# Bucket totals by two digits, node counts inside the first sort, keys loaded one chunk ahead, weights loaded during the second sort

**Profiler page.** One profiled execution on the slowest core, in us unless ns is written; L12 is line 12 of the kernel. 1 busy time (PEld: TensorE's weight loads), 2 busy tenths in 40 slices (PEclk: granted clock), 3 DMA queues, 4 the chain that ended last, 5 costly groups with the idle time before them and its releaser, 6 DMA issues. The chain is left out here.

```text
span 36757.7 us, 442832 instructions
## 1 busy us (share of the span) xinstructions
PE 27737.6 (75%) x91956; PEld 15930.9 (43%) x91957; DVE 25860.5 (70%) x34107; ACT 12358.7 (34%) x38546; POOL 28300.5 (77%) x30158
## 2 busy tenths in 40 slices
PE   6333346655583333499999999999999999999999
PEld 5000014445583333344444444444444444444444
DVE  8444432222451121399999999999999999999998
ACT  0000001111200000155555555555555555555554
POOL 1776777767507767699979997999799979988997
PEclk8555556655655555599999999999999999999999
DMA  0221012221310000111111111111111111111111
GB/s 19 48 47 29 23 39 82 81 33 27 84 41 14 14 14 14 23 49 49 49 45 49 49 49 45 49 49 49 45 49 49 49 45 49 49 45 48 49 49 44
DMA packets 1452401, 1590.59 MB, mean 43 GB/s; under 512 B 953756, under 2 KB 1115535, under 8 KB 1346959
## 3 DMA queue, kind: packets, MB, share of 16 engines
q1 hardware_dynamic: 743720, 1056.16, 9.1%
q0 software_dynamic: 645120, 473.02, 7.4%
q10 hardware_dynamic: 63360, 59.50, 0.6%
HBM read 1342.34 MB, written 246.33 MB: 43 GB/s over the span
## 5 line engine op out<-in xcount | busy, mean ns | idle before, releaser
L2066 PE MATMUL l3m_p_w<-en,l3m_hid 128*128 128x512 f32 x39936 | 19534.1, 617 | 177.2 <-DVE l3m_prod L2147 101.1
L2136 DVE TENSOR_REDUCE l3m_xg<-l3m_prod 128x32 f32<-128x1056 f32 x9984 | 12423.2, 1244 | 0.3
L1957 POOL DMA_INDIRECT l3m_xg<-wide_table,l3m_mt x9984 | 9783.8, 980 | 2452.9 <-issue 1549.9
L2147 DVE TENSOR_TENSOR l3m_prod<-l3m_p_w,l3m_xg 128x704 f32<-128x704 f32 x9984 | 8827.0, 884 | 542.0 <-ACT l3m_rest L2010 541.9
L1966 POOL TENSOR_TENSOR l3m_prod<-l3m_rest,l3m_xg 128x320 f32<-128x320 f32 x9984 | 8741.6, 876 | 366.6 <-ACT l3m_rest L2010 192.5
L2066 PEld LDWEIGHTS l3m_p_w<-en,l3m_hid 128*128 128x128 f32 x39936 | 6785.0, 189 | 5141.0 <-issue 4795.3
L2010 ACT COPY l3m_rest<-l3m_p_w 128x320 f32<-128x320 f32 x9984 | 4254.7, 426 | 9434.1 <-PE l3m_p_w L2066 8033.8
L2082 PEld LDWEIGHTS l3m_p_sum<-room,l3m_apart 128*125 128x125 f32 x21120 | 3936.3, 197 | 5586.1 <-issue 5586.1
L1996 ACT ACTIVATE l3m_apart<-iota_lo,l3m_lo 128x125 f32<-128x125 f32 x9984 | 3998.6, 401 | 0.0
L2082 PE MATMUL l3m_p_sum<-room,l3m_apart 128*125 x21120 | 3318.9, 246 | 644.6 <-issue 619.9
L893 POOL DMA_INDIRECT l2a_rows<-table,l2a_mt x1664 | 1575.9, 947 | 1619.3 <-DMA l2a_mt<-dst_meta 1112.6
(11 more groups left out here) (378 smaller groups left out, 19850.9 us busy)
## 6 DMA issues: line engine op xcount, KB each, us to landing
l3m_hid<-hid_t SPq DMA_DIRECT2D x624, 1024.0 KB
l3m_xg<-wide_table,l3m_mt POOLq DMA_INDIRECT x9984
hid_t<-l_hid SPq DMA_DIRECT2D x110, 1024.0 KB, 4.0
order_src_bk<-dst_bucket SPq DMA_DIRECT2D x52, 808.0 KB
order_dst_bk<-src_bucket SPq DMA_DIRECT2D x52, 808.0 KB
l_rec<-by_dst SPq DMA_DIRECT2D x110, 272.0 KB, 2.8
l_xg<-table,l_mt POOLq DMA_INDIRECT x1760
l1a_xg<-table,l1a_mt POOLq DMA_INDIRECT x1760, 2.4
```

The lines of the kernel that those rows point to most:

```text
L1957: pool.indirect_dma_start(xg[s][:, j, 0:2 * D], None, wide_table[:, :], bass.IndirectOffsetOnAxis(ap=mt[s][:, j, 0:1].bitcast(I32), axis=0 ...
L2066: ins = pe.matmul(p_w[j % 2][:, c * 512:(c + 1) * 512], hid[s][:, j * P:(j + 1) * P], en2[:, c * 512:(c + 1) * 512], start=True, stop=True)
L2136: dve.tensor_reduce(xg[s][:, j, 2 * D:3 * D], prod[j % RING][:, :, :], AX, ALU.add).then_inc(msgs, 1)
L2147: dve.tensor_tensor(prod[j % RING][:, 0:OWN, 0:D], o_i(p_w[j % 2][:, 0:OWN * D]), state_of(s, j, OWN), ALU.mult).then_inc(used, 1)
```

**Starting point.**

| what | value |
|---|---|
| time of the profiled execution | 36,759.45 us |
| its span in the profile | 36,757.7 us |
| granted TensorE clock, mean | 0.807 |
| GpSimd busy | 28,300.5 us (77%) |
| VectorE busy | 25,860.5 us (70%) |
| first sort, GpSimd's scatters | 797.9 to 2,935.1 us |
| second sort, GpSimd's scatters | 3,014.4 to 5,147.9 us |
| L282, place compare of 16 columns, mean | 2,232 ns |
| L286, bucket compare of 16 columns, mean | 1,815 ns |
| L531, a scatter in a sort, shortest / median / longest | 954 / 958 / 2,012 ns |

**Computes.**

```python
x = _layernorm(x + _L0_gnn_ref(x, src, dst, edge_weight, ...))       # sum of x[dst]*w over src, then @ weight
x = _layernorm(x + _L1_gnn_ref(x, ..., edge_index))                  # edge MLP with two batch norms, sum over src
x = _layernorm(x + _L2_gnn_ref(x, edge_index, ...))                  # two graph convolutions; needs deg
x = _layernorm(x + _L3_gnn_ref(x, edge_attr_32, src, dst, ...))      # six steps of edge-wise 32x32 messages and a GRU

# in L2:
deg = jax.ops.segment_sum(ones, dst, num_segments=n_nodes) + 1.0
inv_sqrt = jax.lax.rsqrt(deg)
norm = inv_sqrt[src] * inv_sqrt[dst]
```

**Change tried.** The separate counting stage now finds bucket totals only, by the key's two digits (its upper part, 13 values, and its lower three bits): VectorE compares each digit with each of its values, four parts of 416 columns for either end, and TensorE multiplies high by low hits, eight columns at once, so that the wanted counts lie on the diagonal blocks of a 104 by 64 result; a masked sum folds them. The node counts move into the first sort's chunks, behind the chunk's positions, and add up in one PSUM tile. In both sorts the keys are loaded on all 128 partitions, for two chunks before the loop and then two chunks on as soon as a buffer is read. The weights are cleared by VectorE at the end of the first sort and loaded from ScalarE's queue in the second; `wih`, `whh` and `en2` lend their memory to the keys until then.

```diff
@@ -127,6 +127,11 @@
         acc_room = sb("acc_room", [LO, W + (G - 1) * D])
         ACC = acc_room[:, 0:W]
         deg = sb("deg", [LO, NB])
+        w_gates = sb("w_gates", [P, 7 * P])
+        wih, whh = w_gates[:, 0:4 * P], w_gates[:, 4 * P:7 * P]
+        dst_b16 = w_gates[:, :].bitcast(BF16)[:, 0:COLS]
+        en2 = sb("en2", [EH, D * D])
+        dst_lo16 = en2[:, :].bitcast(BF16)[:, 0:COLS]
         start_s = sb("start_s", [P, 1])
         start_d = sb("start_d", [P, 1])
         off_s = sb("off_s", [1, TILES], I32)
@@ -174,7 +179,6 @@
                     dve.memset(ones_b[:, :], 1.0)
                     dve.memset(eps_t[:, :], EPS)
                     dve.memset(acc_room[:, :], 0.0)
-                    dve.memset(deg[:, :], 0.0)
                     dve.memset(band[:, :], 0.0)
                     dve.drain()
                     dve.memset(band[:, P - P // 8:P], 1.0)
@@ -195,8 +199,7 @@
             place = ph.sb("place", [P, COLS])
             lo = [ph.sb(f"lo{k}", [P, COLS]) for k in range(2)]
             bucket = [ph.sb(f"bucket{k}", [P, COLS]) for k in range(2)]
-            lo16 = [ph.sb(f"lo16{k}", [P, COLS], BF16) for k in range(2)]
-            bucket16 = [ph.sb(f"bucket16{k}", [P, COLS], BF16) for k in range(2)]
+            bucket16 = [ph.sb("bucket16", [P, COLS], BF16), dst_b16]
             loaded, keyed, kept = ph.sem("loaded"), ph.sem("keyed"), ph.sem("kept")
             with nc.Block() as block:
                 @block.sync
@@ -245,73 +248,97 @@
                         if k == 1:
                             dve.scalar_tensor_tensor(out=place[:, :], in0=bucket[k][:, :], scalar=float(LO),
                                                      in1=lo[k][:, :], op0=ALU.mult, op1=ALU.add)
-                        dve.tensor_copy(lo16[k][:, :], lo[k][:, :])
-                        dve.drain()
+                            dve.tensor_copy(dst_lo16[:, :], lo[k][:, :])
                         dve.tensor_copy(bucket16[k][:, :], bucket[k][:, :]).then_inc(keyed, 1)
             ph.end()
 
 
-            HG = 16
-            HN = COLS // HG
-            hit_lo = [ph.sb(f"hit_lo{s}", [P, HG, LO], BF16) for s in range(2)]
-            hit_b = [[ph.sb(f"hit_b{k}{s}", [P, HG, NB], BF16) for s in range(2)] for k in range(2)]
+            HIGH, LOW = -(-NB // 8), 8
+            PER = P // HIGH // 4 * 4
+            PART = COLS // 4
+            assert PART % PER == 0
+            digit = ph.sb("digit", [P, COLS], I32)
+            high16 = [ph.sb(f"high16{k}", [P, COLS], BF16) for k in range(2)]
+            low16 = [ph.sb(f"low16{k}", [P, COLS], BF16) for k in range(2)]
+            hit_h = [ph.sb(f"hit_h{s}", [P, HIGH, PART], BF16) for s in range(2)]
+            hit_l = [ph.sb(f"hit_l{s}", [P, LOW, PART], BF16) for s in range(2)]
+            turn8 = ph.sb("turn8", [P, LOW])
+            block8 = ph.sb("block8", [P, P // LOW])
+            same8 = ph.sb("same8", [P, P])
+            picked = ph.sb("picked", [P, LOW, PER])
+            folded = ph.sb("folded", [P, LOW])
+            spread8 = ph.sb("spread8", [NB, LOW])
             total = [ph.sb(f"total{k}", [NB, 1]) for k in range(2)]
             p_deg = [ph.ps(f"p_deg{s}", [P, 512]) for s in range(2)]
             p_tot = [ph.ps(f"p_tot{s}", [P, 512]) for s in range(2)]
-            hits, counted, summed = ph.sem("hits"), ph.sem("counted"), ph.sem("summed")
+            hits, counted, fold_ok, spread_ok = (ph.sem(n) for n in ("hits", "counted", "fold_ok", "spread_ok"))
+            QH = HIGH * PER
+
+            def by_digit(t):
+                return t[:, :, :].rearrange("p d c -> p (d c)")
+
             with nc.Block() as block:
                 @block.vector
                 def _(dve):
+                    def digits(k):
+                        dve.tensor_copy(qi[:, :], bucket[k][:, :])
+                        dve.drain()
+                        dve.tensor_scalar(digit[:, :], qi[:, :], 3, None, ALU.arith_shift_right)
+                        dve.tensor_scalar(qi[:, :], qi[:, :], LOW - 1, None, ALU.bitwise_and)
+                        dve.drain()
+                        dve.tensor_copy(high16[k][:, :], digit[:, :])
+                        dve.tensor_copy(low16[k][:, :], qi[:, :])
+                        dve.drain()
+
+                    def find(n):
+                        k, s = n // 4, n % 2
+                        cols = slice(n % 4 * PART, (n % 4 + 1) * PART)
+                        if n >= 2:
+                            dve.wait_ge(counted, n - 1)
+                        for d in range(HIGH):
+                            dve.tensor_scalar(hit_h[s][:, d, :], high16[k][:, cols], float(d), None, ALU.is_equal)
+                        for d in range(LOW):
+                            ins = dve.tensor_scalar(hit_l[s][:, d, :], low16[k][:, cols], float(d), None, ALU.is_equal)
+                        ins.then_inc(hits, 1)
+
+                    digits(0)
+                    for n in range(4):
+                        find(n)
+                    digits(1)
+                    for n in range(4, 8):
+                        find(n)
+                    dve.tensor_reduce(turn8[:, :], ident[:, :].rearrange("p (n a) -> p a n", a=LOW), AX, ALU.add)
+                    dve.tensor_reduce(block8[:, :], ident[:, :].rearrange("p (n a) -> p n a", a=LOW), AX, ALU.add)
+                    dve.drain()
+                    dve.tensor_copy(same8[:, :].rearrange("p (n a) -> p n a", a=LOW),
+                                    block8[:, :, None].broadcast_to([P, P // LOW, LOW]))
+                    dve.drain()
                     for k in range(2):
-                        dve.memset(total[k][:, :], 0.0)
-                    dve.drain().then_inc(summed, 2)
...
+                        dve.wait_ge(counted, 4 * k + 4)
+                        dve.tensor_tensor(picked[0:QH, :, :], p_deg[k][0:QH, 0:LOW * PER].rearrange("p (d c) -> p d c", c=PER),
+                                          turn8[0:QH, None, 0:PER].broadcast_to([QH, LOW, PER]), ALU.mult)
+                        dve.drain()
+                        dve.tensor_reduce(folded[0:QH, :], picked[0:QH, :, :], AX, ALU.add).then_inc(fold_ok, 1)
+                        dve.wait_ge(spread_ok, k + 1)
+                        dve.tensor_tensor(spread8[:, :], p_tot[k][0:NB, 0:LOW], turn8[0:NB, :], ALU.mult)
+                        dve.drain()
+                        dve.tensor_reduce(total[k][:, :], spread8[:, :], AX, ALU.add)
+                        dve.drain()
 
                 @block.tensor
                 def _(pe):
-                    with pe.Fori(0, HN // 2) as i:
-                        for s in range(2):
...
+                    for n in range(8):
+                        k, s = n // 4, n % 2
+                        pe.wait_ge(hits, n + 1)
+                        step = PART // PER
+                        for m in range(step):
+                            ins = pe.matmul(p_deg[k][0:QH, 0:LOW * PER], by_digit(hit_h[s])[:, m::step], by_digit(hit_l[s])[:, m::step],
+                                            start=n % 4 == 0 and m == 0, stop=n % 4 == 3 and m == step - 1)
+                        ins.then_inc(counted, 1)
+                    for k in range(2):
+                        pe.wait_ge(fold_ok, k + 1)
+                        pe.matmul(p_tot[k][0:NB, 0:LOW], same8[0:QH, 0:NB], folded[0:QH, :],
+                                  start=True, stop=True).then_inc(spread_ok, 1)
             ph.end()
 
 
@@ -386,7 +413,60 @@
             ph.end()
 
 
...
+        weights = []
+        w0 = blocks("w0", D, D, 4, a["L0_gnn_weight"])
...
+                                for k, at in ((0, 0), (1, 1), (2, at_n))]))
+
+        def order(other, bucket_d, lo_d, recs, R, start, cols_of, blank_from, counts, loads):
 
             FILL = max(f for f in range(1, 64) if (cols_of - blank_from) % f == 0)
             FILLS = (cols_of - blank_from) // FILL
@@ -412,6 +492,12 @@
                 p_pos = ph.ps("p_pos", [P, 512])
                 p_zero = ph.ps("p_zero", [P, 512])
                 p_run = [ph.ps(f"p_run{s}", [P, PIECE]) for s in range(2)]
+                HG = CC // 2
+                if counts:
+                    hit_lo = [ph.sb(f"hit_lo{h}", [P, HG, LO], BF16) for h in range(2)]
+                    hit_b = [ph.sb(f"hit_b{h}", [P, HG, NB], BF16) for h in range(2)]
+                    p_deg = ph.ps("p_deg", [P, 512])
+                hits, counted, w_in = ph.sem("hits"), ph.sem("counted"), ph.sem("w_in")
                 keys_in = [ph.sem(f"keys_in{s}") for s in range(2)]
                 rec_in = [ph.sem(f"rec_in{s}") for s in range(2)]
                 sent = [ph.sem(f"sent{s}") for s in range(2)]
@@ -426,40 +512,52 @@
                     @block.sync
                     def _(sp):
 
+                        def keys(c, s):
+                            sp.dma_start(bk[s][:, :],
```

(104 more changed lines are left out.)

272 lines of the change are left out of this document (122 added, 150 removed).

**Effect.** New time over old: 0.9872, so faster.

The kernel with the change takes 36,292.96 us (median of four runs, 36,286.33 to 36,308.66), beside 36,759.85 us for the kernel before, run at the same time: a ratio of 0.9872 with a 95% interval of 0.9856 to 0.9887, 467 us less. The forecast was 36,255 us, within 36,080 to 36,420.

A forecast was written before the change was run, and what follows sets the result against it. Three stages in series: counting bound by VectorE's comparisons, sorts by GpSimd's scatters, weights by issuing loads. Savings of 555, 49 and 65 us (669) less 165 us given back, net 504: 36,255 us, range 36,080 to 36,420.

The forecast's parts named there:

- the node counts: First sort: four two-SBUF-input comparisons in each of 52 chunks delay GpSimd about 3.2 us a chunk, 165 us given back.
- the weights: Weights stage: its loads go behind the second sort's last scatters, saving 49 us with the stage's start and end.
- the counting stage: Before the sorts: 620 us of VectorE comparisons removed, an estimated 65 us in their place, 555 us saved.
- the starts: Start of each sort: 37.10 us of waiting for first keys shrinks to about 5, 65 us for two sorts.
- the price of the 416 small matmuls: New counting stage: about 48 us of matmuls, overlapping VectorE's comparisons, at the rate of the present matmuls.
- strided operands: Counting matmuls: part of the strongest way to end slower, if they take over five times the estimate.
- worst case: Whole kernel: GpSimd's full standstill together with strided matmuls over five times the estimate, near 36,800 us; slower given 0.02.
- VectorE had room in the sort: First sort: VectorE, idle 17.66 us a chunk, can take 8.1 us more of comparisons; GpSimd may not have room.
- One rival: First sort: GpSimd stands still for all 8.1 us of each chunk, 420 us given back, 36,510 us; chance 0.1.
- The other: First sort: the two-input comparisons hold up nothing, 36,090 us; chance 0.25.
- earlier key loads: Both sorts: GpSimd scatters without a gap, so earlier keys free nothing in the steady state, only at each sort's start.

The follow-up runs named there:

- all three remedies: Kernel after the change plus ramp in PSUM, keys compared in eight pieces and contiguous blocks for the counting matmuls: 35,991.22 us, 0.979 of the kernel before.

**Why the prediction was right, and where its sizes were off.**

The kernel became 467 us faster, where 504 were forecast. The main cause is that the separate counting stage, bound by VectorE's one-hot comparisons, shrank from 620 to 89 us: two digits of 13 and 8 values need 21 comparisons for each end of an edge, 42 in all, where the old form compared with 325 values (100 buckets for either end and 125 places). Each comparison is cheaper, too, 0.44 ns an element with a constant in place of 1.12 ns with a ramp; with fewer of them alone, VectorE would have needed an estimated 78 us for them in place of 31 (42 times 1,664 columns at 1.12 ns). What the stage no longer does, the node counts, went into the first sort and cost 189 us there. The rest came from earlier starts of the sorts (79.5 us) and from the weights (48 us).

The path and each mechanism were forecast rightly. That the total came out within 37 us is in part luck: the counting stage saved 24 us less than forecast and the node counts cost 24 us more, while the starts gave 14.5 us more.

Point by point:

- The forecast said that the counting stage lay fully on the path and that VectorE set its pace: right. The stage that replaces it was put at 65 us, of which matmuls and VectorE's work would each take just under 50 at the same time; it took 89. The term that was too small is the price of the 416 small matmuls, 48 us by the rate of the matmuls before. They took 77.7 us, because the loaded operand was read with neighbours 52 elements apart: 187 ns each, and 88 ns when that operand alone was made contiguous, at the same granted clock of 1.00. That made TensorE the bound of the stage. The forecast did name strided operands as a danger, at over five times the estimate; it was 1.6 times. (Its worst case, near 36,800 us, is also more than its own terms give: a full standstill and five times 48 us of matmuls come to about 36,700.)
- It said that VectorE had room in the sort for 8 us more a chunk, and that GpSimd might not: right, and this is the term that mattered. It took from single rows that a GpSimd operation beginning inside a VectorE operation with two SBUF inputs waits for its end, and made 165 us of it; it was 189, or 185 without the 3 ns by which every scatter was longer in that execution. With the ramp that the comparisons read moved to PSUM, so that they had one SBUF input and the same length, the kernel took 36,089 us, 204 less; with the counting left out of the sort altogether it took 36,094. So the stall is the whole price. The term was slightly small because the meeting is not random: VectorE waits for GpSimd to free an index buffer, is let go just after one scatter has been issued, and its first comparison is 0.1 us old when the next scatter begins. That scatter loses 2 us (2.98 in place of 0.96), in 49 of the 52 chunks, where 0.8 us had been assumed for each of the four. The next two lose 0.5 and 0.9 us, so that the sum came out near.
- One rival, in which GpSimd stands still as long as VectorE counts (8.1 us a chunk, 36,510 us), is refuted. The sort grew by 3.6 us a chunk, one scatter got through beside each comparison, and cut into operations of a quarter of the size the same comparisons cost 94 us less. The other, without any stall, 36,090 us, is what the kernel with the ramp in PSUM does.
- The forecast said that earlier key loads free nothing in the steady state and only the start of each sort: right. Of VectorE's 988 us of key waits in the first sort, 527 vanished when the kernel before loaded its keys on 128 partitions at the old place; that kernel was 63 us faster, all but about 5 us of it from the two starts. The starts gave 79.5 us in the changed kernel, where 65 were forecast. About 58 of them come from the number of partitions alone; the other 22 need the earlier issue as well. The earlier issue alone is worth nothing: behind the fills, a load on 128 partitions was waited for 7 us and one on 101 for 37, and early loads on 101 partitions made the changed kernel 80 us slower. While nothing but a load on 101 partitions was in flight on its queue, that queue took 6.1% of the time of the 16 DMA engines, about one sixteenth. The Trainium skill, "DMA: Bandwidth & Descriptors", section "Why a DMA increments its semaphore by 16 and not by 1", says that a transfer is spread over the largest number of DMA engines, up to 16, that divides the outermost dimension of both its sides. By that rule 101, a prime, uses one engine and 128 use sixteen. The two durations and the share agree with it; no run here shows which engines they are.
- The weights gave 48 us, 49 were forecast: the loads still take 48 us to issue, and all of it lies beside the last scatters.

On the stall, the Trainium skill ("SBUF — State Buffer", section "Who interferes with whom") says that a VectorE instruction with two SBUF inputs contends with GpSimd instructions that read SBUF. It infers, too, that the making of descriptors for GpSimd's own DMAs needs the write side, and so is not held up by such an instruction. The first sentence agrees with what is measured here. The inference does not carry over to these scatters, which take their row numbers from SBUF: 2.98 us in place of 0.96 beside a two-input comparison, and 0.96 again when one of its inputs is in PSUM. Which of GpSimd's accesses is held up, no run here shows.

**What to carry to other kernels.**

Work moved under another engine's stream is free only if it shares nothing with that stream: idle time on VectorE says nothing of what its operations do to GpSimd's. Where a VectorE operation has two SBUF inputs and runs beside GpSimd's DMAs, put the constant one in PSUM (204 us here). One SBUF input is not always enough: the long comparison of the keys had one, and had to be cut short (76 us here). Load broadcast data on 128 partitions rather than on a number like 101, even where fewer are needed, and lay out what TensorE loads so that neighbours are neighbours.

**What the runs showed that was not expected.**

- A load of a stationary operand of 104 bf16 columns with neighbours 52 elements apart makes the matmul 187 ns, contiguous 88 ns. Runs of 8 that lie 416 apart in the moving operand of 64 columns cost nothing beside the contiguous load (88 ns); a moving operand with neighbours 52 apart was not run beside it.
- A comparison with one bf16 input at 0.31 ns an element, all in SBUF, holds up a scatter as well: in the kernel before already, once a chunk. Cut into eight pieces it costs VectorE 1.2 us a chunk more and saves 76 us over both sorts.
- Loading 1,024 KB on 128 partitions lands in 7.2 us (median); 808 KB on 101 partitions were waited for over 37 us.
- Short operations do not always let GpSimd through. At the start of layer 0, beside 32 f32 comparisons of 0.3 us that follow one another for 8.2 us, the first gather takes 8.17 us in the kernel with the ramp in PSUM and 8.26 us in the one with all three remedies, and 1.07 us after the change. The program is the same there; why it differs is open.
